# One-bank jobs in the idle value bank, evenly spaced tiles and weight rows 3.8 steps apart

### What is the reference?

```python
# attention: q = layernorm(x), k = v = ctx
scores = einsum('bhqd,bhkd->bhqk', qh, kh) / sqrt(hd)
scores = where(causal, scores, -10000.0)          # ki <= qi + (1601 - 512)
x = x + tanh(g_xattn) * (softmax(scores) @ vh)
# feed-forward: rows and weights rounded to fp8 values, with one scale per row
g = qlinear(qx, sx, sc, w_gate)[:, down_reorder_index]
u = qlinear(qx, sx, sc, w_up)[:, down_reorder_index]
t = silu(g) * u
x = x + tanh(g_ffn) * qlinear(quant(t)..., w_down)
```

### What does the change do?

A job that needs one bank goes into the value bank that the running head pair does not use, if that bank exists at this step and the last job put there is at least two steps old; otherwise it takes a slot as before. These are "turn", "suf", "shift", "rows", "down", the query part of "stage", and the weight rows of the gate and up matrices, whose scales now lie in the same bank as the rows. Such a job waits until the output in that bank has been copied out, and the first value product of a head pair waits for the reader of the last such job. The slots rotate among the remaining jobs only. Tiles 9 to 11 run with the full spacing of their parts, 22 steps apart, and the last down product of the attention stage moves to the second step from the end; tile 10 is rounded by the way of the others, and tile 11 alone keeps the mask. The weight rows of gate and up come 3.8 steps apart in place of 3.

```diff
@@ -78,28 +78,26 @@
     H_COLS = (slice(0, HC * P), slice(HC * P, I))
     TILES = B * QT
     TAIL = TILES - QT
-    TILE_STEPS = 27
+    TILE_STEPS, TILE_PERIOD = 27, 22
     END = LAST + 8
 
     def tile_base(n):
 
-        return STEPS * (n + NG) + (15 if n < TAIL - 1 else 6)
+        return STEPS * (n + NG) + 15 if n < TAIL - 3 else LAST - 1 - TILE_PERIOD * (TAIL - n)
 
     def with_mask(n):
 
-        return n in (TAIL - 2, TAIL - 1)
+        return n == TAIL - 1
 
     def sized(n):
 
-        return n + 1 if n < TAIL - 2 else n - 1
-
-    def close_step(k):
-
-        return k if k <= 7 else 7 + (k - 6) // 2 if k <= 17 else k - 5
+        return n + 1 if n < TAIL - 1 else n
 
     def tiles_at(at):
-        wide = [(n, at - tile_base(n)) for n in range(TAIL - 2) if 0 <= at - tile_base(n) < TILE_STEPS]
-        return wide + [(n, k) for n in (TAIL - 2, TAIL - 1) for k in range(TILE_STEPS) if close_step(k) == at - tile_base(n)]
+        now = [(n, at - tile_base(n)) for n in range(TAIL) if 0 <= at - tile_base(n) < TILE_STEPS]
+        if at == LAST + 7:
+            return [(TAIL - 1, DOWN_AT)]
+        return [(n, k) for n, k in now if (n, k) != (TAIL - 1, DOWN_AT)]
 
     PERIOD, NORM_ROWS, ROW_STATS, SCALE_ROWS, ROUND_ROWS, TURN_ROWS, KEEP_ROWS = 20, 0, 17, 58, 61, 43, 89
     UP, GATE, BEND, GATE_UP, HIDDEN = (49, 62, 62, 68), (102, 105, 107, 112), (102, 112, 113, 117), (72, 84, 84, 84), (106, 113, 114, 123)
@@ -116,7 +114,7 @@
 
 
     def weight_base(j):
-        return 1 + 7 * j if j < DC else 1 + 7 * DC + 3 * (j - DC)
+        return 1 + 7 * j if j < DC else 1 + 7 * DC + 19 * (j - DC) // 5
 
     def weight_turn_at(j):
         return weight_base(j) + (6 if j < DC else 4)
@@ -129,12 +127,29 @@
 
 
     banks, before_in_bank, latest, dve_count, act_count = {}, {}, {}, {}, {}
-
-    def numbered(*job):
-        if job[0] in ("rows", "up", "hidden", "down") and job[1] >= TAIL:
+    spare, spare_at, before_values, slots = {}, {}, {}, []
+
+    def fits_one_bank(job):
+        return job[0] in ("turn", "suf", "shift", "rows", "down") or job[0] == "stage" and job[2] == 0 or job[0] == "weight" and job[1] >= DC
+
+    def spare_bank(at):
+
+        pp = min((at - LAG) // NT, GALL * PAIRS - 1)
+        rest = (at - LAG) % NT
+        if at < LAG + 1 or rest in (0, NT - 1) and at < LAST + LAG:
+            return None
+        return 2 + (pp + 1) % 2
+
+    def numbered(*job, at=None):
+        one = spare_bank(at) if at is not None and fits_one_bank(job) else None
+        if one is not None and at - spare_at.get(one, -9) >= 2:
+            banks[job], spare[job] = one, min((at - LAG) // NT, GALL * PAIRS - 1)
+            spare_at[one] = at
+        elif job[0] in ("rows", "up", "hidden", "down") and job[1] >= TAIL:
             banks[job] = 2 * (sum(1 for other in banks if other[0] in ("rows", "up", "hidden", "down") and other[1] >= TAIL) % 4)
         else:
-            banks[job] = 4 + 2 * (len(banks) % 2)
+            banks[job] = 4 + 2 * (len(slots) % 2)
+            slots.append(job)
         before_in_bank[job] = latest.get(banks[job])
         latest[banks[job]] = job
         if job[0] not in ("weight", "shift", "rows", "hidden") and not (job[0] == "up" and job[1] >= TAIL):
@@ -153,28 +168,32 @@
     for at in range(END):
         gg, u = divmod(at, STEPS)
+        if LAG <= at < LAST + LAG and (at - LAG) % NT == 0:
+            before_values[(at - LAG) // NT] = latest.get(2 + (at - LAG) // NT % 2)
         if gg + 2 < GALL and u in STAGE_AT:
-            numbered("stage", gg + 2, STAGE_AT[u])
+            numbered("stage", gg + 2, STAGE_AT[u], at=at)
...
         for j in range(NJ):
             if at == weight_turn_at(j):
-                numbered("weight", j)
+                numbered("weight", j, at=at)
+    last_spare = [latest[n] for n in (2, 3)]
+    latest.update({2: None})
@@ -294,7 +313,7 @@
 
         def slot(job):
 
-            return ps[:, bank(job):bank(job) + 2, :].rearrange("p a b -> p (a b)")
+            return ps[:, bank(job):bank(job) + (1 if job in spare else 2), :].rearrange("p a b -> p (a b)")
 
         consts, gin, idx_in = sem("consts"), sem("gin"), sem("idx_in")
         gate_mm, gate_th, ps_clear = sem("gate_mm"), sem("gate_th"), sem("ps_clear")
@@ -598,7 +617,7 @@
         def weight_keep(act, j):
             act.wait_ge(wT_mm, j + 1)
             n = bank(("weight", j))
-            scales = ps[:, n + 1, 512 - P:512]
+            scales = ps[:, n + (j < DC), 512 - P:512]
             if j >= DC:
                 t, c0 = (j - DC) // 2, (j % 2) * I
                 nc.scalar.copy(wgu[:, :, c0 + t * P:c0 + (t + 1) * P],
@@ -793,20 +812,30 @@
                     if k == KEEP_HIDDEN:
                         turn_hidden(act, n)
 
-        def free_slot(pe, job):
-
-            before = before_in_bank[job]
-            if before is None:
-                if banks[job] < 4:
-                    pe.wait_ge(ex_done, 2 * LAST)
-                    pe.wait_ge(o_ev, GALL * PAIRS)
-                return
-            if before[0] == "up" and before[1] >= TAIL:
-                pe.wait_ge(v_ready, GC * before[1] + before[2] + 1)
+        def taken(pe, before):
             if before in dve_count:
                 pe.wait_ge(dve_free, dve_count[before])
             if before in act_count:
                 pe.wait_ge(act_free, act_count[before])
+
+        def free_slot(pe, job):
+
+            before = before_in_bank[job]
+            if job in spare:
+                if spare[job] >= 1:
+                    pe.wait_ge(o_ev, spare[job])
+            elif before is None:
+                if banks[job] < 4:
+                    pe.wait_ge(ex_done, 2 * LAST)
+                    pe.wait_ge(o_ev, GALL * PAIRS)
+                    for last_job in last_spare if banks[job] == 2 else ():
+                        taken(pe, last_job)
+                return
+            if before is None:
+                return
+            if before[0] == "up" and before[1] >= TAIL:
+                pe.wait_ge(v_ready, GC * before[1] + before[2] + 1)
+            taken(pe, before)
 
         def stage_turn(pe, gg, part):
             job = ("stage", gg, part)
@@ -909,6 +938,8 @@
             pp = gg * PAIRS + i
             if t == 0 and pp >= 2:
                 pe.wait_ge(o_ev, pp - 1)
+            if t == 0:
+                taken(pe, before_values[pp])
             if g == 0 and i == 0:
                 pe.wait_ge(vf_in[t], 16 * (b + 1))
                 if b == 0 and t == 0:
@@ -973,7 +1004,7 @@
             for c in range(DC if j >= DC else IT):
                 nc.tensor.transpose(bank16(n + c // 8, bf16)[:, (c % 8) * P:(c % 8 + 1) * P], quant[:, c, :], idb[:, :])
             pe.wait_ge(diag_ready, j + 1)
-            nc.tensor.matmul(ps[:, n + 1, 512 - P:512], onesf[:, :], diag[:, :], start=True, stop=True).then_inc(wT_mm, 1)
+            nc.tensor.matmul(ps[:, n + (j < DC), 512 - P:512], onesf[:, :], diag[:, :], start=True, stop=True).then_inc(wT_mm, 1)
 
         @block.tensor
         def _(pe):
```

More of the change, by code:

```diff
@@ L155, in flamingo_gated_block @@
         gg, u = divmod(at, STEPS)
+        if LAG <= at < LAST + LAG and (at - LAG) % NT == 0:
+            before_values[(at - LAG) // NT] = latest.get(2 + (at - LAG) // NT % 2)
         if gg + 2 < GALL and u in STAGE_AT:
-            numbered("stage", gg + 2, STAGE_AT[u])
+            numbered("stage", gg + 2, STAGE_AT[u], at=at)
         if turned_at(at) is not None:
-            numbered("turn", turned_at(at))
+            numbered("turn", turned_at(at), at=at)
         if gg < GALL and u == SUF_AT:
-            numbered("suf", gg)
+            numbered("suf", gg, at=at)
         if max_job_at(at) is not None:
-            numbered("max", *max_job_at(at))
+            numbered("max", *max_job_at(at), at=at)
         if gg + 1 < GALL and u == MT_AT:
-            numbered("shift", gg + 1)
+            numbered("shift", gg + 1, at=at)
         for n, k in tiles_at(at):
             if k == ROWS_AT:
-                numbered("rows", n)
+                numbered("rows", n, at=at)
             if k in UP_AT:
-                numbered("up", n, UP_AT.index(k))
+                numbered("up", n, UP_AT.index(k), at=at)
             if k == HIDDEN_AT:
-                numbered("hidden", n)
+                numbered("hidden", n, at=at)
             if k == DOWN_AT:
-                numbered("down", n)
+                numbered("down", n, at=at)
         for j in range(NJ):
             if at == weight_turn_at(j):
-                numbered("weight", j)
+                numbered("weight", j, at=at)
+    last_spare = [latest[n] for n in (2, 3)]
+    latest.update({2: None})
     for at in range(TAIL_END):
```

### What does the profiler show before the change?

How to read it: one execution, slowest core, us unless ns; L and a number is a source line. 1 busy time by engine, 2 the same in 40 slices (tenths; PEclk the granted TensorE clock), 3 DMA queues, 4 the chain that set the end, 5 groups by cost and what they waited for, 6 DMA issues and landing times.

```text
span 1098.6 us, 21029 instructions
## 1 busy us (share of the span) xinstructions
PE 950.9 (87%) x7706; PEld 393.5 (36%) x7706; DVE 846.8 (77%) x1421; ACT 683.9 (62%) x1385; POOL 310.6 (28%) x335
## 2 busy tenths in 40 slices
PE   4588788988899999999989989999989999888465
PEld 2223333333333433343333333343434343343332
DVE  7878788887778787777787978787777777645787
ACT  2156566776666676766666767667676666665443
POOL 3011333333101324132332314142323223334222
PEclk9979898999999999999999999999999999999778
DMA  7972422232483312122842221216822020000001
GB/s 149 129 207 64 116 73 60 70 98 69 99 119 72 89 40 60 41 61 68 133 69 60 69 70 31 63 38 122 123 55 61 9 55 10 11 11 1 10 1 38
DMA packets 157230, 74.87 MB, mean 68 GB/s; under 512 B 111096, under 2 KB 142920, under 8 KB 157128
## 3 DMA queue, kind: packets, MB, share of 16 engines
q1 hardware_dynamic: 155240, 67.70, 28.6%
q0 software_dynamic: 1760, 5.77, 1.9%
q10 hardware_dynamic: 128, 0.07, 0.0%
HBM read 43.28 MB, written 4.19 MB: 43 GB/s over the span
## 4 chain that ended last, share of the span: by engine, by line
PE 40%; DVE 39%; issue 11%; ACT 5%; POOL 4%; DMA 1%; SPq 0%; DVEq 0%; ACTq 0%; POOLq 0%
DVE mch L1150 18%; PE ps L920 12%; PE ps L896 7%; PE ps L941 6%; PE ps L839 5%; PE ps L964 3%; DVE ff L1057 2%; PE ps L844 2%; DVE ff L1053 1%; DVE upd L1193 1%; ACT pr L667 1%; DVE ff L1232 1%; DVE cmb L1183 1%; DVE hmax L1246 1%; PE ps L902 1%
## 5 line engine op out<-in xcount | busy, mean ns | idle before, releaser
L667 ACT ACTIVATE pr<-ps 128x512 f32<-128x512 f32 (+4 forms) x832 | 397.0, 530 | 201.9 <-PE ps L896 106.7
L1150 DVE TENSOR_REDUCE mch<-ps 128x2 f32<-128x1024 f32 (+4 forms) x416 | 432.4, 1056 | 60.6 <-PE ps L839 32.2
L920 PE MATMUL ps<-pr,vf 128*33 128x512 f32 (+4 forms) x1664 | 379.5, 535 | 0.0
L896 PE MATMUL ps<-qst,kst 97*64 97x512 f16 (+4 forms) x1600 | 249.8, 369 | 12.8 <-ACT pr L667 9.9
L839 PE MATMUL ps<-kTh,qTh 32*128 32x512 f16 (+4 forms) x832 | 154.9, 370 | 57.5 <-DVE mch L1150 39.9
L839 PEld LDWEIGHTS ps<-kTh,qTh 32*128 32x128 f16 x832 | 39.4, 91 | 269.6 <-DVE mch L1150 113.3
L896 PEld LDWEIGHTS ps<-qst,kst 97*64 97x64 f16 (+1 forms) x1600 | 77.6, 111 | 102.8 <-ACT pr L667 65.5
L920 PEld LDWEIGHTS ps<-pr,vf 128*33 128x33 f32 (+1 forms) x1664 | 86.5, 112 | 55.5 <-issue 3.5
L1232 DVE SCALAR_TENSOR_TENSOR ff<-ps,scs,wsb 128x352 f32<-128x352 f32 x56 | 32.4, 582 | 51.8 <-PE ps L941 51.8
L941 PE MATMUL ps<-wgu,t_T 128*64 128x352 bf16 x768 | 65.4, 312 | 0.0
L477 POOL TENSOR_TENSOR t_q<-ff 128x768 bf16<-128x768 f32 (+1 forms) x24 | 40.4, 1686 | 83.8 <-DVE ff L1057 83.8
(11 more groups left out here) (156 smaller groups left out, 1187.8 us busy)
## 6 DMA issues: line engine op xcount, KB each, us to landing
kst<-kTh SPq DMA_DIRECT2D x128, 100.1 KB, 2.2
ksrc<-in_ctx SPq DMA_DIRECT2D x16, 768.0 KB
vf<-in_ctx SPq DMA_DIRECT2D x48, 256.0 KB, 5.6
kst<-kTl SPq DMA_DIRECT2D x64, 100.1 KB, 2.2
xs<-in_x SPq DMA_DIRECT2D x16, 256.0 KB, 4.1
qst<-qTh SPq DMA_DIRECT2D x128, 32.0 KB, 1.9
near<-in_ctx SPq DMA_DIRECT2D x4, 1024.0 KB, 7.7
out<-xs SPq DMA_DIRECT2D x16, 256.0 KB, 2.0
```

The costliest lines, as they stand in the source:

```text
L667: nc.scalar.activation(pr[0:kn, n % NP, q0:S], ps[0:kn, j, q0:S], ACT.Exp, scale=SCALE).then_inc(ex_done, 1)
L896: last = nc.tensor.matmul(ps[a:e, j, q0:S], kst[s][0:ST, r, k0 + a:k0 + e], qst[s][0:ST, r, q0:S], start=True, stop=(t < DT))
L920: nc.tensor.matmul(ps[64 * j:64 * j + VW, 2 + pp % 2, q0:S], vf[0:kn, t, h, :], pr[0:kn, n % NP, q0:S], start=(t == 0), stop=(t == NT - 1) ...
L1150: nc.vector.tensor_reduce(mch[:, qt, 2 * hp:2 * hp + 2, c], both[:, :, 0:k1 - k0], AX.X, ALU.max).then_inc(dve_free, 1)
```

### What were the times without the change?

| | |
|---|---|
| time, median of 3 runs | 1102.44 us (1102.4 to 1105.43) |
| the profiled execution's own time | 1100.36 us |
| its span | 1098.6 us |
| TensorE matmul busy | 950.9 us (87%) |
| VectorE busy | 846.8 us (77%) |
| ScalarE busy | 683.9 us (62%) |
| GpSimd busy | 310.6 us (28%) |
| mean granted TensorE clock | 0.967 |
| chain of waits, shares | TensorE 40%, VectorE 39%, issue 11%, ScalarE 5%, GpSimd 4% |

### Did it help?

The edit saved 1.6% of the run time.

The changed kernel takes 1085.74 us (median of 4 runs, 1085.51 to 1086.92), beside 1103.4 us for the kernel before: a ratio of 0.984, with a 95% interval from 0.9822 to 0.9858. It is 17.7 us faster by the medians, and 14.8 us by the two traces (spans of 1098.6 and 1083.8 us).

A forecast was written before the change was run, and what follows sets the result against it. TensorE was taken to bound the kernel, with short stalls from two rotating PSUM slots; 14, 9 and 3 us made 26 us, of which 23 were kept, giving 1079 us, between 1064 and 1093 us.

The forecast's parts named there:

- The weight stage: While weights are quantized, 137 to 302 us: TensorE idle falls from 13.7% to 5.1%, 22.6 - 8.4 = 14 us gained.
- The middle: Between 320 and 880 us: half of TensorE's 19.1 us idle in front of the 512-wide maxima goes, some 9 us.
- The end: From 961 us: last down product fills the gap before the tail's first row turn, tiles spread more evenly, 3 us.
- The strongest way to the other side: First value product of 32 head pairs waits for its bank's reader, 1.7 us each: 54 us lost, near 1130 us.

### Why was the prediction right in direction and short in its terms?

The kernel was forecast at 1079 us, with a range from 1064 to 1093 us, and took 1085.74 us, 17.7 us faster than before. The main cause of the gain is that TensorE jobs which need one PSUM bank no longer take turns with the score maxima in two slots of two banks while the weights are quantized: with this part of the change alone the kernel took 1092.71 us, beside 1102.74 us before. The wider spacing of the weight rows alone took it to 1096.35 us, the new placement of tiles 9 to 11 alone to 1100.25 us.

**The weight stage: 14 us forecast, 11.2 us measured.** The step was that TensorE's idle share there would fall to that of the middle. From the first gate row to the first feed-forward tile, 209.5 us became 198.3 us. TensorE's idle time, the only thing that the forecast counted on, fell by 7.7 us, from 24.3 us to 16.6 us (length less busy time), that is to 8.4% and not to the middle's 5.1%. The other 3.5 us came as shorter matmul time, 185.23 to 181.72 us for the same work, at a mean granted clock of 0.99 in place of 0.97; that the term came so near is in part luck. The forecast also put all of the idle time down to the slots. All waits for a reduction of maxima there fell from 10.0 to 3.3 us. The largest of them is this, before (the score maxima wait for VectorE's reduction of an earlier one: total, times, longest):

```profile
PE ps L839 <- DVE mch L1150: 7.5, 10, 1.7
```

And after:

```profile
PE ps L868 <- DVE mch L1181: 3.3, 6, 1.5
```

But TensorE's waits for weight rows that GpSimd quantizes, which no bank removes, grew from 3.6 to 5.6 us. The forecast said that nearly all 22 gate and up rows would leave the slots. By the schedule only 10 do, since a job gets the idle bank only if the last one there is two steps old, and no bank is offered around a change of head pair. The banks alone shorten the stage by 8.1 us, the spacing alone by 6.1 us. That they remove partly the same stalls would account for the 11.2 us of both, but is not shown: two traces of the unchanged stage, that of the kernel before and that of the kernel with the tiles alone, differ by 2.5 us in idle time. With the banks alone but all weight rows back in the slots the kernel took 1097.16 us, 5.5 us less than before, so the other one-bank jobs and the weight rows both have a part in the gain.

**The middle: 9 us forecast, 1.0 us measured.** This is the step that failed: half of the 19.1 us of idle time in front of the maxima was to go, as seven of the 40 slot jobs of a group with a tile left the slots. That a one-bank job in a slot pushes the maximum behind it onto the one just before was right; how many jobs leave, and which of them cost, was not. Only five leave, two output turns, the suffix sums, the shift and the query part of the staging. The rows job of the tiles comes one step after the query part and is kept out by the same rule, and the down product falls on a step at which no bank is offered. And the waits do not lie evenly over the jobs. TensorE's waits in the middle before were these (L839 makes the maxima, L853 is the shift, and VectorE's L1166 reads the suffix sums):

```profile
PE ps L839 <- DVE mch L1150: 17.3, 20, 1.3
PE ps L839 <- ACT t_T L727: 5.6, 8, 0.7
PE ps L853 <- DVE ff L1232: 3.4, 9, 0.4
PE ps L839 <- DVE sw L1166: 1.7, 2, 0.9
```

And after, where the last two are gone:

```profile
PE ps L868 <- DVE mch L1181: 18.6, 18, 2.0
PE ps L868 <- ACT t_T L746: 5.6, 8, 0.7
```

Of the 17.3 us before, 15.6 us lie at two steps of a group, and all of the 18.6 us after: where the first two-bank staging job and a maximum share a step, and at the maximum after the rows job. At the first, two jobs want both slots within one step, which the change leaves as it was. At the second, the rows job still takes a slot and pushes the maximum to the slot of the maximum just before, whose reduction of 1.23 us has only begun. The waits that did go, at the shift (3.4 us), the suffix sums (1.7 us) and the query staging (1.7 us), were the small ones, and 3.0 us of them came back at the two large ones. TensorE's idle time fell from 29.6 to 26.5 us over 522 us, and matmul time rose from 492.64 to 494.75 us, at a mean granted clock of 0.99 in place of 1.00, which took back 2.1 of the 3.1 us. With the query part put back into the slots, so that the rows job gets the bank, the middle takes 512.3 us in place of 521.2, the waits for reductions there fall from 18.6 to 10.4 us, and the kernel takes 1078.15 us. So the gain was there to be had, at one particular job.

The Trainium skill, "Perfetto Trace Analysis", section "Optimization Strategy" under "Identifying Performance Opportunities", reads the same gap repeating on the engine that should be saturated as a sign that there may not be enough PSUM for the next tile. This case agrees: a gap of about a microsecond stood behind the rows job in each of nine tiles, and went when that job was put into the idle value bank.

**The end: 3 us forecast, about 3 us measured.** From step 349 to the last step the kernel is 4.8 us shorter, and the tail is 1.7 us longer. The new placement of tiles 9 to 11 alone made the whole kernel 2.5 us faster, near the term. The last down product runs in the gap before the tail's first row turn, where TensorE's wait fell from 11.4 to 6.4 us. The turn itself came no sooner (15.8 us after the last step began, 15.3 us before the change), so what the move can gain is the place that the product left. It takes 4.25 us there, at a mean granted clock of 0.60; in the kernel with the tiles alone it took 2.56 us there at 1.00, about the 2.54 us that it took before within the stream of matmuls. The tail's own length goes in part with the clock: 88.6 us after at a mean granted clock of 0.76, and 85.8 us at 0.84 in the kernel with the rows job in the bank, which has the same tail. But at an equal 0.78 it is 87.0 us with the spacing alone and with the banks alone, which have the tail of before, and 88.6 us with the tiles alone. So part of the 1.7 us belongs to the change; half a microsecond of it lies ahead of the first row turn.

**The strongest way to the other side did not come up.** The first value product of a head pair now waits for the reader of the last job in its bank, feared at up to 54 us in all. The value products have 0.0 us of idle time before them in the pages of the profile of both kernels, so the readers were done in time. Whether the two steps for which no job is put there are needed for that, no run shows.

Of 26 us forecast from the terms, 3 us were struck off for waits that come back elsewhere. The traces give 14.8 us, the medians 17.7 us: the traced execution of the kernel before took 1100.36 us, 3.0 us less than the median, that of the changed kernel 1085.51 us, 0.2 us less. The time fell into the range because the range was wide, some 14 us to either side; that covered the middle's missing 8 us.

### What carries over to other kernels?

A wait total on a line says how much there is, not which job makes it: place the waits by step of the schedule and see which job sits in the slot, before counting how many jobs a new buffer takes over. When jobs rotate through two slots, the cost of an odd job falls on the job behind it. Here it was large where two users of the same slot came closer together than their reader's time, and small elsewhere; give the spare bank to the job that does this. Print the schedule that a placement rule yields: a rule of "two steps apart" here gave the bank to a job that hardly needed it (1.7 us of waits in the middle) and kept out the one worth 8.9 us of the middle.

### What did the runs show of the hardware?

The matmuls of one stretch of the weight stage ran longer in one execution than in another for the same work. Steps 45 to 61 (length, busy times with counts, clock in the last column but two) in the kernel before:

```profile
175.50:214.80 39.30, 36.71 (x262) 13.54 (x258) 32.95 (x61) 26.46 (x60) 13.90 (x16) 0.91 0.31 83
```

In the kernel with the tiles alone, which has the same schedule there:

```profile
177.90:214.60 36.70, 33.91 (x262) 12.71 (x258) 32.60 (x61) 26.48 (x61) 14.31 (x16) 1.00 0.34 88
```

And in the changed kernel:

```profile
172.70:206.90 34.20, 31.79 (x250) 11.69 (x246) 30.12 (x54) 24.29 (x56) 11.38 (x14) 1.00 0.34 86
```

The same 262 matmuls took 2.8 us longer at a mean granted clock of 0.91 (part of the stretch at the lower of the two levels, 1.2 GHz) than at 1.00 (2.4 GHz throughout); before the fall TensorE had been busy 34.44 of 40.9 us. The changed kernel has 12 matmuls fewer in these steps, since the wider spacing puts four weight rows there in place of six; so some 2.1 of the 4.9 us between the first row and the last are work moved to later steps.

How much of the 3.5 us of matmul time saved in the weight stage is due to the change, and how much to where the clock fell in this one execution, is open. With the tiles alone the clock fell in other steps (43.5 us in steps 29 to 45, where the kernel before took 40.9 us), and the stage took 208.8 us with 186.99 us of matmul time. The five kernels with the banks, the spacing or both have 181.72 to 183.33 us, which suggests that the change has a part in it; each was traced once.

In the middle the clock goes the other way. The four kernels with jobs in the idle bank have 494.41 to 494.75 us of matmul time there at a mean granted clock of 0.99, the three without 492.60 to 492.64 us at 1.00, for the same 4144 matmuls. In the changed kernel one fall to the lower level lasted from 557.0 to 560.4 us; in the 48.6 us ahead of it TensorE had been busy for 45.32 us. So it came with the banks in every trace; why is not shown.
